# One-core attention and routed feed-forward kernel: x1 and router share read from PSUM, constants on ScalarE and GpSimd, routing in five groups

## The edit

The columns of the projection are laid out anew (output, a column for epsilon, output times gamma, router share). ScalarE no longer copies the projection from PSUM; VectorE multiplies the router share by the deviation for each batch and makes x1 directly from PSUM, near the start of its step, and the next projection waits for both. The deviations of the two normalisations get powers of their own: one of two columns for each batch's x1, and one for one or two batches of the input. The constants of the projection and of the biases are made by ScalarE and GpSimd for the most part. The residual is added two steps later with four buffers in place of eight. The logit part from the value projection is read from PSUM, both tiles by one instruction, as are the value copy, the exponential of the key and `phi_k`. The groups are 4, 4, 4, 2 and 2 batches, and the scatters are placed at most one batch to a step up to step 24: batches 0 to 13 in steps 11 to 24, and 14 and 15 in step 25.

```diff
-    O_, A_, G_, PJW = 0, D, D + E, 2 * D + E
+
+    O_, G_, A_, PJW = 0, D + 1, 2 * D + 1, 2 * D + 1 + E
 
     BQ, BKV, BPJ, BIASW = 0, D, D + KVW, D + KVW + PJW
 
 
-    GROUPS = [(0, 4), (4, 8), (8, 10), (10, 12), (12, 14), (14, 15), (15, 16)]
+    GROUPS = [(0, 4), (4, 8), (8, 12), (12, 14), (14, 16)]
     PT = TB * max(hi - lo for lo, hi in GROUPS)
     GROUP_OF_LAST = {hi - 1: n for n, (lo, hi) in enumerate(GROUPS)}
     assert GROUPS[-1][1] == NB
+
+    NORMS = [(0, 1), (1, 2), (2, 3)] + [(b, min(b + 2, NB)) for b in range(3, NB, 2)]
...
+            def scale_projection():
+                pool.wait_ge(S["affine_in"], 32)
+                pool.wait_ge(S["proj_o_done"], 1)
+                g.tensor_tensor(wpj[:, G_:G_ + D], wpj[:, O_:O_ + D], gamma_b[:, :], ALU.mult)\
+                 .then_inc(S["wpg_done"], 1)
+                g.memset(bias_f[0:65, BPJ + D:BPJ + D + 1], (LN_EPS * D) ** 0.5)
+                pool.wait_ge(S["proj_o_done"], 2)
+                g.tensor_tensor(bias_f[0:65, BPJ + G_:BPJ + G_ + D], bias_f[0:65, BPJ:BPJ + D],
+                                gamma_b[0:65, :], ALU.mult).then_inc(S["proj_bias_done"], 1)
+
...
-                b1, b3, b6 = at(1), at(3), at(6)
-                if b1 is not None or b6 is not None:
-                    lo, hi = (0 if b1 is not None else 1), (2 if b6 is not None else 1)
-                    if b1 is not None:
-                        pool.wait_ge(S["moments1_done"], b1 + 1)
-                    if b6 is not None:
-                        pool.wait_ge(S["moments2_done"], b6 + 1)
-                    if b1 is not None and b6 is not None:
-                        pool.sem_inc(S["passed_gate"], 1)
-                    g.tensor_scalar_add(var_eps[:, s, lo:hi, :], moments[:, s, lo:hi, :, 1], LN_EPS)\
-                     .then_inc(S["eps_added"], 1)
-                    pool.wait_ge(S["eps_added"], s)
-                    g.tensor_tensor(rstd[:, s, lo:hi, :], var_eps[:, s, lo:hi, :], neg_half[:, lo:hi, :], ALU.pow)\
-                     .then_inc(S["rstd_done"], 1)
+                b5, b6 = at(5), at(6)
+                if b6 is not None:
+                    pool.wait_ge(S["moments2_done"], b6 + 1)
+                    g.tensor_tensor(rstd2[:, b6, :], var_eps2[:, b6, :], neg_half[:, 0:TB], ALU.pow)\
+                     .then_inc(S["rstd2_done"], 1)
+                if s == 2:
+                    scale_projection()
                 if s == 3:
+                    projection_bias_rest()
+                if s == 4:
+                    projection_bias_last()
+                if s == 6:
                     write_padding()
                 if s == 2:
                     number_tokens()
...
-                if b3 is not None:
-                    if b3 == 0:
+                if b5 is not None:
+                    if b5 == 0:
                         pool.wait_ge(S["affine_in"], 32)
-                    if b3 >= 8:
-                        pool.wait_ge(S["x1_done"], b3 - 7)
+                    if b5 >= 4:
+                        pool.wait_ge(S["x1_done"], b5 - 3)
                         pool.sem_inc(S["passed_gate"], 1)
-                    pool.wait_ge(S["xx_done"], b3 + 1)
-                    g.tensor_tensor(resid[:, b3 % 8, :, :], xx[:, b3 % 2, :, :],
+                    pool.wait_ge(S["xx_done"], b5 + 1)
+                    g.tensor_tensor(resid[:, b5 % 4, :, :], xx[:, b5 % 2, :, :],
                                     beta_b[:, :].unsqueeze(1).to_broadcast([P, TB, D]), ALU.add)\
                      .then_inc(S["resid_done"], 1)
+                for n in (norm_of(0), norm_of(1)) if s == 0 else (norm_of(s + 1),):
+                    if n is not None:
+                        lo, hi = NORMS[n]
+                        half = neg_half[:, 0:TB * (hi - lo)].rearrange("p (b t) -> p b t", t=TB)
+                        pool.wait_ge(S["moments1_done"], hi)
+                        g.tensor_scalar_add(var_eps1[:, lo:hi, :], moments1[:, lo:hi, :, 1], LN_EPS)\
+                         .then_inc(S["eps1_added"], 1)
+                        pool.wait_ge(S["eps1_added"], n + 1)
+                        g.tensor_tensor(rstd1[:, lo:hi, :], var_eps1[:, lo:hi, :], half, ALU.pow)\
+                         .then_inc(S["rstd1_done"], 1)
             pass_1(step)
...
-            def router_shares():
+            def turn_projection():
                 pe.wait_ge(S["wpg_done"], 1)
                 t_.transpose(wpg_T_ps, wpj[:, G_:G_ + D], ident[:, :]).then_inc(S["wpg_T_in_ps"], 1)
-                pe.wait_ge(S["bias_g_done"], 1)
+                pe.wait_ge(S["bias_g_done"], 2)
                 t_.matmul(share_ps[:, 0, :], bias_g_b[:, :], router_c[:, 0:E], start=True, stop=True)
                 t_.matmul(share_ps[:, 1, :], beta_c_b[:, :], router_c[:, 0:E], start=True, stop=True)
+
+            def router_shares():
                 pe.wait_ge(S["wpg_T_done"], 1)
                 t_.matmul(share_ps[:, 2, :], wpg_T[:, :], router_c[:, 0:E], start=True, stop=True)\
                   .then_inc(S["share_in_ps"], 1)
...
                         pe.wait_ge(S["v_done"], b3)
+                        pe.wait_ge(S["logit_b_done"], b3)
...
+                if s == 4:
+                    turn_projection()
+                if b5 is not None:
...
+                    mm.then_inc(S["attnT_in_ps"], 1)
                 if b3 is not None:
...
                         pe.wait_ge(S["proj_const"], 2)
+                        pe.wait_ge(S["proj_low_done"], 1)
                     else:
                         pe.wait_ge(S["moments2_done"], b5)
-                        pe.wait_ge(S["proj_done"], b5)
+                        pe.wait_ge(S["x1_done"], b5)
+                        pe.wait_ge(S["logit_a_done"], b5)
...
+                b1, b2, b3, b4, b5, b6 = at(1), at(2), at(3), at(4), at(5), at(6)
                 if b6 is not None:
                     h = b6 % 2
                     act.wait_ge(S["proj_in_ps"], b6 + 1)
                     for t in range(TB):
-                        i = a.activation(squares[:, h, t, :], proj_ps[t][:, O_:O_ + D], ACT.Square,
-                                         scale=D ** -0.5, accum_out=moments[:, b6 + 6, 1, t, 1:2])
+                        i = a.activation(squares[:, h, t, :], proj_ps[t][:, O_:O_ + D + 1], ACT.Square,
+                                         scale=D ** -0.5, accum_out=var_eps2[:, b6, t:t + 1])
                     i.then_inc(S["moments2_done"], 1)
...
+                if b4 is not None:
+                    act.wait_ge(S["xn_done"], b4 + 1)
+                    act.wait_ge(S["grow1_done"], normalised_for(b4) + 1)
+                    if b4 >= 2:
+                        act.wait_ge(S["resid_done"], b4 - 1)
                     for t in range(TB):
-                        i = a.copy(proj[:, b6 % 4, t, :], proj_ps[t][:, A_:PJW])
-                    i.then_inc(S["proj_done"], 1)
+                        i = a.activation(xx[:, b4 % 2, t, :], xn[:, b4 % 4, t, :], ACT.Identity,
+                                         bias=moments1[:, b4, t, 0:1], scale=grow1[:, b4, t:t + 1])
+                    i.then_inc(S["xx_done"], 1)
                 if b3 is not None:
                     h = b3 % 2
                     act.wait_ge(S["kv_in_ps"], b3 + 1)
                     if b3 >= 2:
-                        act.wait_ge(S["logit_b_done"], b3 - 1)
-                    for t in range(TB):
-                        i = a.copy(v_sb[:, h, t, 0:E + D], kv_ps[t][:, B_:KVW])
-                    i.then_inc(S["v_done"], 1)
-                    for t in range(TB):
-                        i = a.activation(exp_k[:, h, t, :], kv_ps[t][:, 0:D], ACT.Exp, bias=-1.0)
-                    i.then_inc(S["expk_done"], 1)
...
+                if b1 is not None:
+                    n = normalised_for(b1)
+                    act.wait_ge(S["nb1_done"], n + 1)
+                    for t in range(TB):
+                        i = a.activation(xn[:, b1 % 4, t, :], x_tile(b1, t), ACT.Identity,
+                                         bias=nb1[:, b1, t:t + 1], scale=rstd1[:, b1, t:t + 1])
+                    i.then_inc(S["xn_done"], 1)
+                    if b1 == NORMS[n][0]:
+                        lo, hi = NORMS[n]
+                        act.wait_ge(S["std1_done"], n + 1)
+                        a.activation(grow1[:, lo:hi, :], std1[:, lo:hi, :], ACT.Identity, bias=1.0)\
+                         .then_inc(S["grow1_done"], 1)
+                if s == 2:
+                    centre_projection()
                 if s == 3:
+                    projection_bias_high()
+                if s == 4:
+                    projection_bias_low()
...
+            def take_shares():
+                PA = slice(BPJ + A_, BPJ + PJW)
+                dve.wait_ge(S["share_in_ps"], 1)
+                v.tensor_copy(bias_f[ROWS, PA], share_ps[ROWS, 0, :]).then_inc(S["a_step"], 1)
+                v.tensor_copy(wpj[:, A_:A_ + E], share_ps[:, 2, :])
```

(205 more changed lines are left out.)

279 lines of the change are left out of this document (102 added, 177 removed).

## The program it belongs to

```python
# x: 16 sequences of 256 tokens, 128 channels; 16 heads of 8; 8 experts, hidden width 512
def attention(H):                        # H = layernorm(x)
    q, k, v = split(H @ W_qkv.T + b_qkv)
    q, k = elu(q) + 1, elu(k) + 1
    kv = einsum('bhnd,bhnv->bhdv', k, v)
    out = (q @ kv) / clip(sum(q * k.sum(tokens)), 1e-6)
    out = out @ W_proj.T + b_proj
    return layernorm(out) * gamma + beta + H
def ffn(t):                              # t = layernorm(x1)
    logits = t @ Wr                      # top-2 of 8, softmax of the two, only the first expert is used
    y = gelu(t @ W1[top1]) @ W2[top1]
    return w_top1 * y
x1 = x + attention(layernorm(x))
out = x1 + ffn(layernorm(x1))
```

## The kernel as it stood

| what | value |
|---|---|
| median of 3 runs | 219.49 us (218.23 to 219.69) |
| profiled execution, own time | 219.88 us |
| its span | 218.1 us |
| TensorE busy, mean granted clock | 167.7 us (77%), 0.912 |
| VectorE busy | 142.9 us (65%) |
| ScalarE busy | 116.4 us (53%) |
| GpSimd busy | 129.8 us (60%) |
| GpSimd busy from 60 to 110 us | 37.86 of 50 us |
| VectorE busy from 60 to 110 us | 41.3 of 50 us |
| indirect DMA of the rows, line 347 | 32 of mean 1.018 us |
| power for the deviations, line 366 | 21 of mean 0.887 us |

### One profiled run, no edit

One profiled execution on the slowest core, in us unless ns is written; L12 is line 12 of the kernel. 1 busy time (PEld: TensorE's weight loads), 2 busy tenths in 40 slices (PEclk: granted clock), 3 DMA queues, 4 the chain that ended last, 5 costly groups with the idle time before them and its releaser, 6 DMA issues.

```text
span 218.1 us, 4835 instructions
## 1 busy us (share of the span) xinstructions
PE 167.7 (77%) x1167; PEld 140.5 (64%) x1168; DVE 142.9 (65%) x656; ACT 116.4 (53%) x391; POOL 129.8 (60%) x187
## 2 busy tenths in 40 slices
PE   6749499987988678885141528999999999999930
PEld 2337277764766466663021117999999999999930
DVE  3786969989999998873837136557666665755210
ACT  4376279968777758763010006455656566555510
POOL 4384133333777774888887234077777767688750
PEclk9997979999999999999575855799999999999996
DMA  4999100000000000111011122232222221101100
GB/s 123 354 414 401 58 5 0 0 2 5 22 28 24 20 21 12 37 40 52 24 49 49 36 61 52 65 98 63 67 71 72 69 55 53 41 29 39 41 7 0
DMA packets 9993, 14.50 MB, mean 66 GB/s; under 512 B 2201, under 2 KB 8219, under 8 KB 9582
## 3 DMA queue, kind: packets, MB, share of 16 engines
q1 hardware_dynamic: 7184, 9.16, 13.0%
q0 software_dynamic: 2416, 4.77, 6.5%
q10 hardware_dynamic: 366, 0.27, 0.5%
HBM read 9.42 MB, written 5.22 MB: 67 GB/s over the span
## 4 chain that ended last, share of the span: by engine, by line
PE 44%; DVE 22%; POOL 13%; issue 11%; DMA 4%; ACT 1%; POOLq 1%; SPq 0%; ACTq 0%; DVEq 0%
PE bank L568 15%; PE bank L578 15%; POOL expert_rows L347 6%; PE bank L506 3%; DVE rows L878 3%; PE bank L488 2%; POOL rstd L366 2%; PE bank L496 2%; DVE phi_k L855 2%; PE bank L562 2%; DMA x_sb<-x 2%; DVE phi_q L918 2%; PE bank L472 1%; POOL out L407 1%; DVE logit_b L903 1%
## 5 line engine op out<-in xcount | busy, mean ns | idle before, releaser
L407 POOL DMA_INDIRECT out<-done,got x39 | 39.3, 1008 | 11.7 <-issue 10.4
L568 PE MATMUL bank<-got_T,w_tile 128*128 128x128 f32 x312 | 43.8, 286 | 1.0 <-ACT got_T L674 1.0
L578 PE MATMUL bank<-w_sb,hid 128*128 x312 | 42.2, 280 | 0.0
L568 PEld LDWEIGHTS bank<-got_T,w_tile 128*128 128x128 f32 x312 | 40.1, 201 | 1.7 <-ACT got_T L674 1.7
L578 PEld LDWEIGHTS bank<-w_sb,hid 128*128 128x128 f32 x312 | 38.8, 195 | 0.4 <-issue 0.3
L347 POOL DMA_INDIRECT expert_rows<-rows,pos x32 | 32.6, 1018 | 8.6 <-issue 8.3
L670 ACT ACTIVATE hid<-bank 128x512 f32<-128x512 f32 x39 | 23.2, 595 | 12.7 <-PE bank L568 12.7
L363 POOL TENSOR_SCALAR var_eps<-moments 128x4 f32<-128x4 f32 (+1 forms) x21 | 5.2, 247 | 33.8 <-issue 15.9
L986 DVE SCALAR_TENSOR_TENSOR done<-bank,gate,got 128x128 f32<-128x128 f32 x39 | 13.6, 348 | 16.9 <-PE bank L578 16.9
L541 PE MATMUL bank<-wpj,attnT 128*128 128x264 f32 x64 | 20.5, 416 | 0.0
L366 POOL TENSOR_TENSOR rstd<-var_eps,neg_half 128x4 f32<-128x4 f32 (+1 forms) x21 | 18.6, 887 | 1.8
(11 more groups left out here) (156 smaller groups left out, 379.2 us busy)
## 6 DMA issues: line engine op xcount, KB each, us to landing
w_sb<-w SPq DMA_DIRECT2D x2, 2048.0 KB, 15.9
got<-expert_rows SPq DMA_DIRECT2D x39, 65.0 KB, 1.9
x_sb<-x SPq DMA_DIRECT2D x1, 1536.0 KB, 8.1
out<-done,got POOLq DMA_INDIRECT x39
expert_rows<-pad_rows POOLq DMA_DIRECT2D x1, 520.0 KB, 11.9
expert_rows<-rows,pos POOLq DMA_INDIRECT x32, 2.4
x_sb<-x SPq DMA_DIRECT2D x2, 128.0 KB, 3.7
x_sb<-x SPq DMA_DIRECT2D x1, 256.0 KB, 4.6
```

The costliest lines, as they stand in the source:

```text
L407: g.indirect_dma_start(out=out, out_offset=bass.IndirectOffsetOnAxis(ap=got[:, t9, TOKEN:TOKEN + 1].bitcast(I32), axis=0), in_=done[:, t9, ...
L568: mm = t_.matmul(hid_ps[h][:, c, :], w1_tile[:, t5 % W1_SLOTS, P * c:P * c + P], got_T[:, h, :], start=True, stop=True)
L578: mm = t_.matmul(y_ps[h], hid[:, h, c, :], w2_sb[:, bass.ds(expert * HID + P * c, P)], start=c == 0, stop=c == CH - 1)
```

## Timing with the edit

Change in run time: -6.0%.

The kernel takes 205.95 us after the change (204.77 to 206.59, four runs), against 219.07 us before in the same sitting: a ratio of 0.940 (95% interval 0.934 to 0.945), 13.1 us less. The profiled execution after took 205.79 us and its span is 204.1 us. Two kernels of the experiments, the one with the start-up put back and the one with single powers alone, each had one execution in a slower state among four: their medians are of all four, their ratios of the other three, whose medians are 213.18 and 212.21 us.

The account below looks back on a forecast made before the run. GpSimd was taken to set pass 1's pace from the first scatter on, that stretch and pass 2 gaining nothing. An earlier start, 2 us from the bias split plus 2.4 us from six steps, gave 4.4 us: 215 us, range 211 to 220.

Parts of the forecast that it names:

- the forecast gain of 4.4 us: Ahead of the first scatter: 2 us from the bias split and 2.4 us from six steps, together 4.4 us.
- I take 2 us off: Start-up: VectorE's bias split, 20.57 to 23.45 us, mostly goes to ScalarE and GpSimd, saving 2 us.
- The second term: Six steps before the first scatter: VectorE loses the grow instruction and merges pairs, 0.4 us each, 2.4 us.
- The third term: First scatter to last: steps 11 to 18 at some 5.0 us, then 16 scatters; about 65 us, nothing gained.
- The fear on the other side: Some twelve steps: x1 holds PSUM banks, waiting for a power behind scatters; 0.7 us each, 223 us; slower, chance 0.14.

## Looking back

### Why the prediction came out too high

The prediction said that GpSimd's scatters set the end of pass 1, that they would not get cheaper, and that the gain is how much earlier the first one starts. That held for the most part: the scatters cost 1.001 us each after and 1.018 before, pass 2 behind them stayed at 97 us, and of the 14.4 us by which the last scatter ended earlier, 10.74 are the first one's. The direction was right; the forecast gain of 4.4 us was a third of the measured one.

The step that failed is "I take 2 us off" for the start-up. It credited the change only with VectorE's split of the projection bias, 2.9 us long. The main cause of the measured 13.1 us is the start-up as a whole: with VectorE's constants and their order put back (and the padding write and the router transposes in their old steps), all else changed, the kernel took 213.25 us, 7.3 us more than the 205.95 us of the change. The transpose that ends the start-up came 7.25 us earlier after the change. Two things were missed. Other constants of VectorE (from 6.9 to 9.5 us and from 11.6 to 14.5 us) stood before the work of the first batches as well; in the second stretch one small instruction took 1.48 us, from 13.05 us on, while GpSimd issued the padding write and added the first residual, both of which the change moved to later steps. And TensorE, left waiting, fell to half clock and then ran the next matmuls at twice their time: the granted clock was 0.50 from 16 to 18 us and 0.55 from 26 to 28 us before, 1.00 in both after, and two pairs of key and value matmuls started 1.10 us apart at 16 us, 0.56 us apart at 21 us. Filling those gaps in the kernel before with matmuls whose results are not used took 2.9 us off it, to 216.18 us. The Trainium skill's page "TensorE: Matmul & The Clock Gate" says in Part 1 that the default state is throttled and that activity releases the throttle; the trace of the kernel before agrees, with a clock of 0.55 and 0.60 from 26 to 30 us behind four microseconds with 0.87 us of matmuls, and 1.00 again from 30 us on, behind four with TensorE busy throughout.

The second term, 2.4 us saved in the six steps before the first scatter, measured 3.5 us (56.87 - 24.89 = 31.98 before, 46.13 - 17.64 = 28.49 after).

The third term, "nothing gained" between the first scatter and the last, measured 3.7 us (64.75 to 61.05). The estimate put the first eight steps with scatters at 5.0 us; from 46.13 us on they took (82.86 - 46.13) / 8 = 4.6 us. It charged half a power of two batches' input to each step, but from 64.9 us on, after batch 15's input, there are none. GpSimd also waits less. Its longest wait in that stretch before:

```profile
84.53 0.23 POOL L363 TENSOR_SCALAR var_eps<-moments 128x4 f32<-128x4 f32 x1 [2.40 <-issue]
```

Five such waits between 59 and 85 us sum to 5.4 us (0.63, 0.67, 0.94, 0.79, 2.40). By the code the power there, one for the input of one batch and the x1 of another, waits for the statistics of two batches; the profile names no releaser, but this longest wait ends 0.2 us after ScalarE's squares of the projection, the last of these statistics (84.34 us). After, four waits sum to 2.3 us (0.40, 0.40, 0.22, 1.31).

The fear on the other side, that x1 held in PSUM and waiting early for a power would stretch each step by 0.7 us, did not come true: VectorE waited 2.8 us for that power in seven steps, but the seven steps took 33.6 us after the change and 38.9 us before, and freeing the banks early, with x1 made from a copy in SBUF, made the kernel no faster (206.61 us).

What the change is named for was small: x1 from PSUM 0.7 us, within the spread of the runs, and the five groups nothing or a loss (with the old seven the kernel took 204.34 us). Which engine is full in a step did change. These are the stretches from `regrouped`, the last VectorE instruction of a batch's attention, of batch 3 to that of batch 10, seven steps. The columns are length, busy time and instruction count of TensorE, its weight loads, VectorE, ScalarE and GpSimd, then granted clock, DMA share and GB/s. Before:

```profile
39.80:78.69 38.89, 31.74 (x206) 24.04 (x206) 35.50 (x162) 29.38 (x123) 23.72 (x31) 1.00 0.05 15
```

after:

```profile
31.41:65.01 33.60, 32.99 (x212) 24.88 (x210) 29.78 (x142) 28.66 (x97) 22.92 (x31) 1.00 0.06 18
```

and with VectorE's work of a step put back (x1 from a copy, single powers, one instruction per tile), a kernel of 213.89 us:

```profile
38.06:72.66 34.60, 32.38 (x208) 24.42 (x207) 33.27 (x170) 30.71 (x121) 24.90 (x37) 1.00 0.05 17
```

Before, VectorE (third busy time) was busy for 35.5 of 38.9 us and TensorE (first) for 31.7. After, TensorE is busy for 33.0 of 33.6 us. With 3.5 of the 5.7 us of VectorE's work put back the stretch grew by 1.0 us only. So the 5.9 us that stay when the start-up is put back (219.1 to 213.25 us) are, as far as this shows, not mainly VectorE's work. They lie behind the start-up: 2.3 us between batch 3 and the first scatter, 3.4 us from there to the end of the last. What is left of the change is the order of the engines and the power of x1 apart from that of the input; these were not undone alone, and how they share the rest stays open. The pairing of the input's powers is not additive with the start-up: undone alone the kernel took 212.62 us, 6.7 more than the change, but by a stall in the start-up, where VectorE waited 2.98 us for a power that stood behind GpSimd's constants.

### What to carry to other kernels

When a saturated queue ends a stage, price a change by when the queue's first item starts, and follow every engine's order from the beginning up to that item, not only the longest instruction that the change removes. A stretch in which TensorE has little to do can be charged twice, once as a wait and once as half clock behind it, as in this start-up; filler matmuls in the gaps are a cheap way to see the second part, here 2.9 us. Where an engine does its work in a fixed order, look at what stands in front of a small result that another engine needs: here a power of 0.7 us, behind 2 us of constants and a wait of 4.4 us for another engine's cast, cost about 6 us.

### What the runs showed of the hardware

Some VectorE instructions whose operands all lie in SBUF are held up while GpSimd's residual add (0.73 us) runs. x1 from SBUF took 335 to 935 ns before, and up to 839 ns when it was made from a copy in SBUF again; from PSUM all 32 took 330 to 346 ns, those of three batches among them while that add ran. The add and x1 after the change, from GpSimd's and VectorE's timelines:

```profile
27.71 0.72 POOL L432 TENSOR_TENSOR resid<-xx,beta_b 128x256 f32<-128x256 f32 x1
27.85 0.60 DVE L956 SCALAR_TENSOR_TENSOR rows<-banks_proj,rstd,resid 128x128 f32<-128x128 f32 x2
```

The Trainium skill's page "SBUF — State Buffer", section "SBUF: two separate sides", says that VectorE, in a 2-port mode or with two SBUF inputs, and GpSimd share a port pair as an exclusive lock and that the loser fully blocks; the trace agrees, with 0.6 us the most that an x1 instruction gained in length. It holds for small instructions too: before the change the `grow` add of two columns took 0.69 us where that add overlapped it and 0.15 us where it did not, and it ended with the add:

```profile
75.73 0.84 POOL L388 TENSOR_TENSOR resid<-xx,beta_b 128x256 f32<-128x256 f32 x1
75.92 0.69 DVE L888 TENSOR_SCALAR grow<-std 128x2 f32<-128x2 f32 x1
```

Not every such instruction is held: the reciprocal of 32 columns took its usual 0.35 us at 32.45 us before the change, wholly inside an add that ran from 32.04 to 32.77 us.
